# Attention loop: turns of the probabilities issued before the products with the values, maxima first on VectorE

### What is the reference?

```python
x = x + tanh(g_xattn[0]) * xattn0(layernorm(x), ctx)   # fp8-quantised product
x = x + tanh(g_ffn[0])   * mixture0(layernorm(x))      # 8 experts, top 2, one shared
# the part that is changed: 4 sequences, 8 heads of 32 channels, 256 tokens
q = layernorm(x); k = v = ctx
qh, kh, vh = (a.reshape(32, 32, 256) for a in (q, k, v))
attn = softmax(einsum('bct,bcs->bts', qh * scale, kh * scale))
x = x + tanh(g_xattn[1]) * einsum('bts,bcs->bct', attn, vh)
x = x + tanh(g_ffn[1])   * mixture1(layernorm(x))
```

### Which lines change?

On TensorE a unit's turn now precedes the values of the older tile, the spread is a step of its own behind the odd units' turns, unit 4's scores go behind the turn of unit 2 and the values of tile 0, and the last spread goes ahead of the last values. On VectorE the products and statistics move to later units, one tile is normalised per unit instead of two per second unit, and the last reciprocal moves ahead of two copies. ScalarE's copies of the weights move with the spreads.

```diff
@@ -615,8 +615,9 @@
             for u in range(1, 2 * NT):
                 exps(u)
                 drain(u - 1)
-                if u % 2 == 1 and u >= 3:
-                    spread(u // 2 - 1)
+                if u % 2 == 0 and u >= 4:
+                    spread(u // 2 - 2)
+            spread(NT - 2)
             drain(2 * NT - 1)
             spread(NT - 1)
 
@@ -892,6 +893,9 @@
                         last = mm(ps[6][h * CH:(h + 1) * CH, 0:S], ctx_t[:, i // 2, k, at:at + CH],
                                   probsT[i % 2][:, h, k, :], start=(k == 0), stop=(k == 1))
                 last.then_inc(pv_psum, 1)
+
+            def spread(i):
+
                 pe.wait_ge(inverted, i + 1)
                 at_least(pe, weight_ready, i)
                 for t in range(2):
@@ -904,13 +908,19 @@
             scores(0)
             scores(1)
             for u in range(2, 2 * NT):
-                scores(u)
+                if u != 4:
+                    scores(u)
+                turn(u - 2)
                 if u % 2 == 0 and u >= 4:
                     values(u // 2 - 2)
-                turn(u - 2)
+                if u == 4:
+                    scores(u)
+                if u % 2 == 1:
+                    spread(u // 2 - 1)
             turn(2 * NT - 2)
             values(NT - 2)
             turn(2 * NT - 1)
+            spread(NT - 1)
             values(NT - 1)
 
             pe.wait_ge(attn_added, NT)
@@ -1440,18 +1450,18 @@
                 if u % 2 == 1:
                     invert(u // 2 - 1)
                 drain(u - 2)
-                if u % 2 == 0:
-                    finish(u // 2 - 2)
-                if u in (4, 6):
-                    normalise(4, row_of, q_normed, range(u, u + 2))
-                if u % 2 == 1 and u >= 7:
-                    dve.wait_ge(attn_added, (u - 5) // 2)
-                    statistics((u - 7) // 2)
+                if u < NT:
+                    normalise(4, row_of, q_normed, range(u, u + 1))
+                if u % 2 == 1 and u >= 5:
+                    finish((u - 5) // 2)
+                if u % 2 == 0 and u >= 8:
+                    dve.wait_ge(attn_added, (u - 6) // 2)
+                    statistics((u - 8) // 2)
+            invert(NT - 1)
             drain(2 * NT - 2)
             finish(NT - 2)
-            invert(NT - 1)
             drain(2 * NT - 1)
-            for i in range(NT - 3, NT - 1):
+            for i in range(NT - 4, NT - 1):
                 dve.wait_ge(attn_added, i + 1)
                 statistics(i)
             finish(NT - 1)
```

### Where does the old version spend its time?

How to read it: one execution, slowest core, us unless ns; L and a number is a source line. 1 busy time by engine, 2 the same in 40 slices (tenths; PEclk the granted TensorE clock), 3 DMA queues, 4 the chain that set the end, 5 groups by cost and what they waited for, 6 DMA issues and landing times.

```text
span 353.5 us, 5254 instructions
## 1 busy us (share of the span) xinstructions
PE 270.8 (77%) x1533; PEld 191.3 (54%) x1533; DVE 194.2 (55%) x504; ACT 121.1 (34%) x339; POOL 105.0 (30%) x142
## 2 busy tenths in 40 slices
PE   0106468989999999999748789986887799999600
PEld 0004345677777777777536466765654566666400
DVE  2899867942333333333389487775488244444433
ACT  2572463222112112211236287885421233322100
POOL 3000520152345444322250010101110636674442
PEclk9999999999999999999955699999999999999965
DMA  6999990011022122101600000000300212232172
GB/s 214 433 425 416 429 374 36 0 57 51 30 67 68 61 65 70 46 33 48 231 21 1 2 0 3 2 0 2 121 0 1 65 55 89 92 99 66 64 278 94
DMA packets 9697, 37.22 MB, mean 105 GB/s; under 512 B 2752, under 2 KB 3776, under 8 KB 8384
## 3 DMA queue, kind: packets, MB, share of 16 engines
q1 hardware_dynamic: 4464, 24.70, 17.5%
q0 software_dynamic: 4224, 12.06, 10.5%
q10 hardware_dynamic: 976, 0.02, 0.2%
HBM read 28.66 MB, written 8.13 MB: 104 GB/s over the span
## 4 chain that ended last, share of the span: by engine, by line
PE 44%; DVE 18%; issue 14%; POOL 9%; DMA 7%; ACT 4%; SPq 0%; POOLq 0%; DVEq 0%; ACTq 0%
PE score L730 15%; PE bank L749 9%; POOL yd L399 5%; PE score L869 5%; PE bank L880 4%; DMA tmp<-yd 3%; PE bank L892 3%; PE bank L738 2%; POOL rows L391 2%; DMA x<-in_x 2%; DVE quant L931 2%; DVE tmp L931 2%; PE bank L760 2%; DMA yd<-tmp,goes_to 1%; ACT tmp L595 1%
## 5 line engine op out<-in xcount | busy, mean ns | idle before, releaser
L730 PE MATMUL score<-W,tmp 128*128 x232 | 79.6, 479 | 0.0
L749 PE MATMUL bank<-W,tmp 128*128 (+1 forms) x260 | 64.6, 380 | 0.0
L399 POOL DMA_INDIRECT yd<-tmp,goes_to x38 | 37.5, 987 | 69.2 <-DVE tmp L1311 68.9
L1304 DVE COPY tmp<-bank 128x384 f32<-128x384 f32 (+1 forms) x38 | 18.8, 495 | 70.2 <-PE bank L738 70.1
L730 PEld LDWEIGHTS score<-W,tmp 128*128 128x128 f32 x232 | 41.2, 190 | 18.8 <-issue 6.9
L749 PEld LDWEIGHTS bank<-W,tmp 128*128 128x128 f32 x260 | 45.5, 191 | 4.3
L391 POOL DMA_INDIRECT rows<-xn,comes_from x38 | 36.7, 965 | 33.3 <-DVE comes_from L1271 22.3
L532 ACT ACTIVATE tmp<-score 128x341 f32<-128x341 f32 (+1 forms) x34 | 14.7, 433 | 61.5 <-PE score L730 61.5
L595 ACT ACTIVATE tmp<-score,negmax 128x256 f32<-128x256 f32 x64 | 29.6, 490 | 6.8 <-DVE negmax L1387 6.2
L525 ACT ACTIVATE tmp<-bank 128x256 f32<-128x256 f32 x38 | 14.6, 383 | 44.1 <-PE bank L760 44.1
L730 PE MATMUL score<-W,xT 128*128 128x341 f32 (+1 forms) x80 | 27.8, 486 | 0.0
(11 more groups left out here) (178 smaller groups left out, 367.0 us busy)
## 6 DMA issues: line engine op xcount, KB each, us to landing
W<-in_w SPq DMA_DIRECT2D x4, 2132.0 KB, 21.9
W<-in_w SPq DMA_DIRECT2D x4, 1408.0 KB, 38.4
tmp<-yd SPq DMA_DIRECT2D x8, 512.0 KB, 5.4
xn<-rows POOLq DMA_DIRECT2D x4, 512.0 KB, 3.5
W<-in_w SPq DMA_DIRECT2D x1, 1066.0 KB, 10.7
ctx_t<-in_ctx_t SPq DMA_DIRECT2D x2, 512.0 KB, 6.2
x<-in_x SPq DMA_DIRECT2D x2, 512.0 KB, 8.3
ctx_n<-in_ctx_n SPq DMA_DIRECT2D x1, 1024.0 KB, 30.6
```

What stands on the lines that cost most here:

```text
L399: g.indirect_dma_start(out=l.yd, out_offset=bass.IndirectOffsetOnAxis(ap=goes_to[:, j:j + 1], axis=0), in_=yrow[j % RING], in_offset=None) ...
L730: last = mm(ps[bank][:, 0:n], tokens, cols(w, k * l.per_kb + at, n), start=(k == 0), stop=(k == KB - 1))
L749: last = mm(bank, hT[t % 2][:, c, :], cols(w, l.down + c * D, D), start=(c == 0), stop=(c == C - 1))
L1304: v.tensor_copy(hT[t % 2][:, 0:l.chunks, :].rearrange("p c t -> p (c t)"), ps[5][:, 0:l.chunks * P]).then_inc(l.hT_by_dve, 1)
```

### How fast was the old version?

| what | value |
|---|---|
| time, median of 3 runs (lowest to highest) | 355.01 us (354.5 to 357.74) |
| the profiled execution, time / span | 355.23 / 353.5 us |
| TensorE busy / VectorE busy / ScalarE busy | 270.8 / 194.2 / 121.1 us |
| attention loop, first scores to last product of the values | 180.1 to 242.7 us |
| TensorE busy 190 to 200 us, granted clock | 6.77 of 10 us, 0.50 |
| TensorE busy 200 to 210 us, granted clock | 9.14 of 10 us, 0.93 |
| TensorE busy 220 to 230 us, granted clock | 9.59 of 10 us, 1.00 |
| start of the odd units' turns behind it | 222.81, 228.84, 234.87 us |

### Did it help?

Run time went up by 0.67%.

Over 20 runs each, the kernel takes 358.96 us after the change (356.41 to 362.35) and 356.48 us before it (354.5 to 358.76). The ratio is 1.0067, with a 95% interval of 1.0043 to 1.0092: a little slower, and outside the range of 350.6 to 355.4 us. The profiled execution after took 361.28 us with a span of 359.5 us, which is above its median, so single stretches are compared here, and not whole spans.

The account below looks back on a forecast made before the run. TensorE was taken to set the pace in attention, with loose places at the start and end. Gains of 1.0 (start), 0.3 (loop) and 1.1 us (end) sum to 2.4, from 355.0 to 352.6 us, range 350.6 to 355.4.

Parts of the forecast that it names:

- the sum: Whole kernel: gains of 1.0 + 0.3 + 1.1 = 2.4 us, behind which everything moves up, from 355.0 to 352.6 us.
- a gap of 3.2 us: Loop start: TensorE idles before unit 4's scores at half clock; filling it with spread and turn keeps about 1.0 us.
- half clock through one pair more: Start: transposes and short gaps hold TensorE's clock down, costing 6 us against 2.4, 358.6 us; slower by over 1%: 0.07.
- The start's own term: Loop start: tile 0's spread and unit 2's turn move into the gap before unit 4's scores; gain about 1.0 us.
- The steady pairs: Middle of the loop: 6.1 against 6.03 us per pair, the first pair losing a wait; 0.3 us gained over the loop.
- the old wait of 0.35 us: Steady pairs: TensorE's idle time before the even unit's scores goes, as values no longer wait for the copy just made.
- a wait of 0.5 us in the first pair: First pair of the loop, 6.6 us before the change: it loses this wait.
- The end: Loop end: last spread goes under the copy's wait, last product follows the values at once, not 0.9 us later; gain 1.1 us.

### Why was the prediction wrong?

**The main cause.** The forecast was 352.6 us, a gain of 2.4 us over 355.0 us from a better start, middle and end of the attention loop; measured were 358.96 us against 356.48. The new order leaves TensorE working only 0.67 of 3.50 us ahead of the scores of unit 6 (a unit is half a tile, 16 in all), and behind that its granted clock falls to 0.50. It fell in three of three profiles of the changed kernel, for 3.4 to 10.2 us, and in that part of the loop in none of two of the kernel before. With thirteen transposes of the identity put into the idle time, and nothing else altered, the changed kernel took 352.91 us instead of 357.85, 1.0% under the kernel before: the clock stayed at 1.00, and unit 6's scores to unit 9's took 9.52 us instead of 13.75, 11.09 and 13.74. So it is the idle time with the fall behind it, and not the order of the real work, that turns the change from a gain into a loss.

**The step that failed: the sum lets everything behind the start move up at full clock.** The prediction took 1.0 us of gain at the start and put the loss of the clock behind it at nothing. It said that unit 3's turn (the transposes of its probabilities) would still wait for VectorE's maximum and copy, and set most of a gap of 3.2 us aside for that. It had no term for the wait of 1.57 us ahead of the spread of tile 1, the matmuls that lay the reciprocals of the sums over 32 channels. In the new order the spread stands directly behind that turn and needs results that hang on unit 5's maximum and on unit 4's exponentials. That wait and the 1.31 us inside the turn lie close together, and together they leave the idle time above. The prediction did name half clock through one pair more as the strongest way to the other side, at 358.6 us, and left 0.07 for a time slower by over 1%; but it looked for that before the clock's first rise, and not for a fall behind it. That 358.6 is near the measured 358.96 is luck: half clock for 10.1 us cost about 4.2 us there, and not 6.

The start's own term came near 1.0 us, in part by luck. Unit 2's scores to unit 6's took 18.57, 19.64 and 18.56 us in the three profiles of the changed kernel, and 19.35 and 19.97 before: 0.7 us less on the mean, with single executions overlapping. The two waits lie in this stretch, and two gains that the forecast did not have made up for them. The clock rose 12.1 to 14.3 us behind the start of unit 2's scores instead of 15.7 to 18.0, and the scores of units 4 and 5, now next to each other, took 1.16 us together, as long as one unit's.

The granted 0.50 is the lower of TensorE's two levels, 1.2 of 2.4 GHz. The Trainium skill, "TensorE: Matmul & The Clock Gate", section "A second HAM failure mode: psum-queue depth-cycling", tells of a bf16 kernel in which frequent small idle times of TensorE between groups of matmuls make the clock swing between its levels, and of the throughput lost by it. The trace of this fp32 kernel agrees in kind, with one fall here in place of a swing: gaps of 1.31 and 1.57 us with 0.66 us of work between them came ahead of it.

**The steady pairs: right in kind, the size wrong.** A pair is two units, the work of one tile. The forecast was that the old wait of 0.35 us goes, that the spread waits some 0.4 us for the reciprocal, that a pair takes 6.1 us instead of 6.03, and that the loop gains 0.3 us, from a wait of 0.5 us in the first pair. The old wait went. The new one measured 0.62 us and the pair 6.43 us: 1.2 us more over three pairs. The spread writes the bank from which ScalarE copies the weights of the tile before, and ScalarE does that only behind another copy of 0.60 us; the prediction left this out. With the two copies exchanged the wait was 0.41 us, for the reciprocal, as forecast, three pairs took 18.70 instead of 19.30 us, and the kernel 354.82 us. With the spread moved one unit later a pair took 5.61 us, without waits, and the kernel 351.26 us. The wait of 0.5 us stood in two pairs before, not in one; where the clock was kept up by the transposes, unit 6's scores to unit 15's took 28.82 us, against 28.82 and 29.10 us in the two profiles of the kernel before, so this term came to between nothing and 0.3 us.

**The end: right.** Forecast 1.1 us of gain; the stretch from unit 15's scores to VectorE's last product took 8.42 us instead of 9.39, 0.97 us, and 8.43 against 9.39 in the second profiles of the two kernels.

**What stays open.** The three profiles of the changed loop give 60.04, 58.46 and 60.02 us from unit 2's scores to the last product, the two of before 57.56 and 58.46: about 1.5 us more on the mean, where the medians differ by 2.5 us. Some of the rest lies behind the loop. From the last product to the end, three of the eight profiles took 112.2 to 113.5 us: two of the changed kernel, and the one with the spread moved a unit later. In these the clock falls to 0.50 once more, some 37 us behind the last product. The five others, both of the kernel before among them, have no fall there and took 109.2 to 110.7 us. The windows from 36 to 42 us behind the last product show it, first in the longest execution of the changed kernel (0.72), then in its shortest (1.00).

```profile
282.78:288.78 6.00, 5.05 (x16) 3.10 (x16) 0.47 (x2) 1.49 (x4) 3.90 (x5) 0.72 0.34 101
```

```profile
280.40:286.40 6.00, 6.00 (x27) 4.12 (x28) 1.79 (x5) 1.94 (x5) 3.16 (x4) 1.00 0.34 104
```

Whether the new order of the loop makes this later fall more likely is not shown. Right behind the loop, some 3 us after the last product, the clock falls for a short time in two of three profiles after and in one of two before, so that does not tell the kernels apart.

### What carries over to other kernels?

A reordering that moves work into one gap can open others behind it: add up TensorE's busy time over the whole stretch that follows, not only the gap that goes. Here two waits of 1.31 and 1.57 us close together were followed by 3.4 to 10.2 us at half the clock, in which a turn of eight matmuls took 1.97 us instead of 1.09. Where such a stretch can't be avoided, needless transposes into a bank that the next real work overwrites can be worth their place: thirteen of them gained 4.5 to 4.9 us here. And a step put right behind the work that it formerly trailed by a unit must be followed to each of its waits, the freeing of its output bank by another engine among them.

### What did the runs show of the hardware that was not expected?

Having fallen, the clock stayed at 0.50 for 10.1 us although TensorE was busy 9.90 us of them; in another execution of the same kernel it came back after 3.4 us, with TensorE busy throughout. The fall also came after the idle stretch, when TensorE had been at work again for 0.9 us (twice) and for 2.1 us (once). And short waits alone did not decide it: behind the loop, some 36 us after the last product, two waits of 0.9 to 1.2 us for gathered rows stand in all eight profiles taken here, and a fall to 0.50 followed them in three of the eight.
